# Second attention of a two-layer cross-attention block: normalising after the heads instead of before the turn, and turning one step sooner

**Profiler page.** One profiled execution on the slowest core, in us unless ns is written; L12 is line 12 of the kernel. 1 busy time (PEld: TensorE's weight loads), 2 busy tenths in 40 slices (PEclk: granted clock), 3 DMA queues, 4 the chain that ended last, 5 costly groups with the idle time before them and its releaser, 6 DMA issues.

```text
span 205.9 us, 4614 instructions; the slowest of 8 cores (205.3 to 206.0 us)
## 1 busy us (share of the span) xinstructions
PE 193.9 (94%) x1702; PEld 162.1 (79%) x1702; DVE 138.8 (67%) x301; ACT 142.6 (69%) x402; POOL 79.0 (38%) x69
## 2 busy tenths in 40 slices
PE   6799999999999999899999898899999999999994
PEld 6599778878878788787787788799876666778993
DVE  3594977615579989876958857634368988577432
ACT  2587699782778898877864765544549989568661
POOL 3205897785601747644401064200069800012200
PEclk9999999999999999999999999999999999999999
DMA  3799999995000014000003901310231000000001
GB/s 69 238 282 340 322 298 347 321 304 153 19 0 3 0 27 181 0 3 0 0 5 115 290 6 35 78 42 0 54 70 29 0 3 2 3 2 3 0 3 45
DMA packets 5714, 19.01 MB, mean 92 GB/s; under 512 B 1166, under 2 KB 2252, under 8 KB 4540
## 3 DMA queue, kind: packets, MB, share of 16 engines
q1 hardware_dynamic: 5692, 18.72, 30.1%
HBM read 16.93 MB, written 0.23 MB: 83 GB/s over the span
## 4 chain that ended last, share of the span: by engine, by line
PE 55%; ACT 12%; DVE 10%; issue 9%; POOL 5%; DMA 5%; SPq 3%; DVEq 0%; ACTq 0%; POOLq 0%
PE banks L237 13%; PE banks L223 7%; PE banks L228 6%; PE banks L224 6%; DMA wv_raw<-in_wv 5%; PE banks L641 3%; PE banks L819 3%; PE banks L791 3%; PE banks L1143 3%; ACT d_probs L1259 3%; SPq L424 3%; ACT b_probs L883 3%; PE banks L805 2%; POOL wk_lo L411 2%; PE banks L1174 2%
## 5 line engine op out<-in xcount | busy, mean ns | idle before, releaser
L883 ACT ACTIVATE b_probs<-banks,b_neg_max 112x375 f32<-112x375 f32 x32 | 18.0, 572 | 3.7 <-DVE b_neg_max L871 3.7
L277 POOL TENSOR_TENSOR ln_rstd<-ln_var_eps,minus_half 112x1 f32<-112x1 f32 (+1 forms) x7 | 4.3, 616 | 41.2 <-DVE ln_var_eps L263 41.2
L237 PE MATMUL banks<-ctxT,wk_hi 128*128 128x378 f32 x60 | 18.7, 366 | 0.4 <-ACT b_probs L883 0.3
L1259 ACT ACTIVATE d_probs<-banks,d_neg_max 112x375 f32<-112x375 f32 x32 | 18.1, 578 | 0.1
L894 DVE TENSOR_SCALAR b_probs<-b_probs,b_rsums 112x375 f32<-112x375 f32 x32 | 17.6, 590 | 0.6
L237 PE MATMUL banks<-wv_hi,ctxT 128*126 128x512 f32 (+1 forms) x54 | 16.4, 364 | 0.0
L1247 DVE TENSOR_REDUCE d_neg_max<-banks 112x2 f32<-112x750 f32 x16 | 15.0, 937 | 1.8 <-PE banks L1143 1.4
L871 DVE TENSOR_REDUCE b_neg_max<-banks 112x2 f32<-112x750 f32 x16 | 14.9, 931 | 0.6 <-PE banks L791 0.2
L843 ACT ACTIVATE b_k_hi<-banks 128x378 fp32r<-128x378 f32 x16 | 7.8, 489 | 8.7 <-PE banks L237 8.6
L237 PE MATMUL banks<-ctxT,wk_lo 128*128 128x378 f32 x40 | 13.4, 335 | 0.0
L819 PE MATMUL banks<-b_probsT,b_v 126*64 126x112 f32 x192 | 12.7, 267 | 0.6 <-ACT b_probsT L904 0.5
(11 more groups left out here) (175 smaller groups left out, 623.9 us busy)
## 6 DMA issues: line engine op xcount, KB each, us to landing
wp_raw<-in_wp SPq DMA_DIRECT2D x1, 2048.0 KB, 25.8
w_raw<-in_w SPq DMA_DIRECT2D x2, 1024.0 KB, 7.7
wk_raw<-in_wk SPq DMA_DIRECT2D x4, 256.0 KB, 6.1
wv_raw<-in_wv SPq DMA_DIRECT2D x2, 512.0 KB, 10.1
wk_raw<-in_wk SPq DMA_DIRECT2D x1, 1024.0 KB, 15.2
wv_raw<-in_wv SPq DMA_DIRECT2D x1, 1024.0 KB, 18.4
wo<-in_wo SPq DMA_DIRECT2D x1, 1024.0 KB, 21.7
wq_raw<-in_wq SPq DMA_DIRECT2D x1, 1024.0 KB, 24.7
```

Of the source, the lines that this page charges most:

```text
L237: ins = nc.tensor.matmul(out, c if turned else w, w if turned else c, start=(i == 0), stop=(i == len(passes) - 1))
L883: nc.scalar.activation(k.b_P[:, 2 * (w % B_BUFS) + j, 0:S], k.bank[2 * p + j][0:N, 0:S], ACT.Exp, bias=k.b_nm[:, p, j:j + 1], accum_out=k. ...
L1259: nc.scalar.activation(k.d_P[:, i % 2, 2 * half + j, 0:S], k.bank[2 * half + j][0:N, 0:S], ACT.Exp, bias=k.d_nm[:, half, j:j + 1], accum_o ...
```

**Starting point.**

- time, median of 2 runs: 209.38 us (208.52 to 210.24)
- time of the profiled execution: 207.97 us
- its span on the slowest core: 206.0 us (205.3 to 206.0 over 8 cores)
- busy: TensorE, VectorE, ScalarE, GpSimd: 193.9, 138.8, 142.6, 79.0 us
- granted TensorE clock: 0.997 to 1.0 of full speed
- chain that ended last: TensorE, ScalarE, VectorE: 55%, 12%, 10% of the span

**Task.**

```python
x = _attn(_ln(x, g1, b1), _ln(x, g1, b1), Wq1, Wk1, Wv1, Wo1, bo1) + x
x = _attn(_ln(x, g2, b2), context, Wq2, Wk2, Wv2, Wo2, bo2) + x      # the second attention
x = _geglu_ff(_ln(x, g3, b3), Wp, bp, Wf, bf) + x

def _attn(xq, xc, Wq, Wk, Wv, Wo, bo):      # 16 heads of 64
    q = (xq @ Wq).reshape(B, N, HEADS, D_HEAD)
    k = (xc @ Wk).reshape(B, S, HEADS, D_HEAD)
    v = (xc @ Wv).reshape(B, S, HEADS, D_HEAD)
    scores = jnp.einsum('bnhd,bshd->bhns', q, k) * scale
    attn = jax.nn.softmax(scores, axis=-1)
    out = jnp.einsum('bhns,bshd->bnhd', attn, v).reshape(B, N, HEADS * D_HEAD)
    return out @ Wo + bo
```

**Modification.** The probabilities are no longer normalised before they are turned. Two matmuls against the identity turn the reciprocal sums of both heads and repeat them over the 64 rows of a head, in a free part of the bank that the heads are written to; VectorE copies this to SBUF and multiplies the heads with it. ScalarE rounds that product from SBUF, and VectorE takes the low part later in the step. The turn in step w is of step w-2 and the heads are of step w-3, in every step of the loop, where the last two steps had an order of their own. The value projections of the second batch entry stand at steps 6, 7, 8, 10, 11 and 13 instead of 7, 8, 9, 11, 12 and 13. Two of nine clock-keeping matmuls at the start are dropped, and GpSimd adds the bias row of the first batch entry ahead of a norm step. The diff is complete but for the declarations of semaphores:

```diff
@@ -149,7 +149,9 @@
     k.ln_st, k.ln_mv, k.ln_rs = stay("ln_stats", [N, B, 6]), stay("ln_mean_var", [N, B, 2]), stay("ln_rstd", [N, B])
     k.ln_ve, k.half = stay("ln_var_eps", [N, B]), stay("minus_half", [N, B])
     k.a_nm, k.a_sm, k.a_rc = [stay(f"a_{n}", [N, 2, 2, 4]) for n in ("neg_max", "sums", "rsums")]
-    k.b_nm, k.b_sm, k.b_rc = [stay(f"b_{n}", [N, 2, 2]) for n in ("neg_max", "sums", "rsums")]
+    k.b_nm, k.b_sm = [stay(f"b_{n}", [N, 2, 2]) for n in ("neg_max", "sums")]
+    k.b_rc = stay("b_rsums", [N, 4, 2])
+    k.b_o, k.b_rT = stay("b_oT", [128, N]), stay("b_rsums_turned", [128, N])
     k.d_nm, k.d_sm, k.d_rc = stay("d_neg_max", [N, 2, 2]), stay("d_sums", [N, B, H]), stay("d_rsums", [N, H])
     k.warm = stay("warm", [1, 2])
 
@@ -493,9 +495,9 @@
             nc.gpsimd.tensor_copy(hi, raw).then_inc(k.hi_pool, 1)
         lo(w)
 
-    def add_row(r, row):
-
-        for b in range(B):
+    def add_row(r, row, first=0, last=B):
+
+        for b in range(first, last):
             pool.wait_ge(k.ln_normed, B * r + b + 1)
             nc.gpsimd.tensor_tensor(k.x[:, b, :], k.x[:, b, :], k.rows[:, row, :], ALU.add).then_inc(k.x_biased, 1)
 
@@ -513,12 +515,13 @@
     lo("ctx1", "wo2a", "wo2b")
     lo("wk3", "wv3", "wp0", "wp1", "wp2", "wp3", "wfa", "wfb")
     norm_pool(nc, pool, k, 2, 0)
-    pool.wait_ge(k.b_norm, B_STEPS)
+    pool.wait_ge(k.b_rcp, B_STEPS)
     hi_lo("wq3")
     pool.wait_ge(k.b_av, U * B)
     nc.gpsimd.memset(k.d_P[:, :, :, S:SP].rearrange("p q j n -> p (q j) n"), 0.0).then_inc(k.pad3_set, 1)
+    add_row(2, 2, 0, 1)
     norm_pool(nc, pool, k, 2, 1)
-    add_row(2, 2)
+    add_row(2, 2, 1)
     d_pool_value_biases(nc, pool, k)
     pool.wait_ge(k.ln_lo, 4 * B)
     for b in range(B):
@@ -720,7 +723,7 @@
 Q_BANK = [6] + [7] * (U - 1)
 AHEAD = 3
 K_BANK = [4, 2, 0, 4, 5] + [2 * ((n - AHEAD + 1) % 2) for n in range(5, B_STEPS)]
-V_STEP = {7: 6, 8: 7, 9: 8, 11: 9, 12: 10, 13: 11}
+V_STEP = {6: 6, 7: 7, 8: 8, 10: 9, 11: 10, 13: 11}
 V_BANK = [1, 3, 1, 2, 3, 0] + [2 * ((w + 1) % 2) + 1 for w in V_STEP]
 
 B_PROJECT = {9: (0, 0, 4), 12: (0, 4, 8), 14: (1, 0, 2), 15: (1, 2, 3), 16: (1, 3, 6), 17: (1, 6, 7), 18: (1, 7, 8)}
@@ -794,7 +797,7 @@
 
 
 def b_tensor_turn(nc, pe, k, w):
-    pe.wait_ge(k.b_norm, w + 1)
+    pe.wait_ge(k.b_exp, 2 * w + 2)
     if w == 0:
         pe.wait_ge(k.pad2_set, 1)
         pe.wait_ge(k.b_kl_done, 5)
@@ -812,7 +815,11 @@
     pe.wait_ge(k.b_pt_act, w + 1)
     pe.wait_ge(k.b_pt_dve, w + 1)
     pe.wait_ge(k.b_v_out, 2 * NS * t + NS * (u // 4 + 1))
-    pe.wait_ge(k.b_ol_done, w)
+    pe.wait_ge(k.b_rcp, w + 1)
+    pe.wait_ge(k.b_o_out, w)
+    for j in range(2):
+        nc.tensor.matmul(k.bank[6][64 * j:64 * j + 64, 128:128 + N], k.b_rc[:, w % 4, j:j + 1].to_broadcast([N, DH]),
+                               k.ident[0:N, 0:N], start=True, stop=True, tile_position=(0, 64 * j))
     for s in range(NS):
         for j in range(2):
             h = 2 * u + j
@@ -884,15 +891,10 @@
                              accum_out=k.b_sm[:, p, j:j + 1]).then_inc(k.b_exp, 1)
 
 
-def b_vector_norm(nc, dve, k, w):
+def b_vector_rsums(nc, dve, k, w):
     p = w % 2
     dve.wait_ge(k.b_exp, 2 * w + 2)
-    nc.vector.reciprocal(k.b_rc[:, p, :], k.b_sm[:, p, :]).then_inc(k.b_rcp, 1)
-    dve.wait_ge(k.b_rcp, w + 1)
-    for j in range(2):
-        at = k.b_P[:, 2 * (w % B_BUFS) + j, 0:S]
-        ins = nc.vector.tensor_scalar(at, at, k.b_rc[:, p, j:j + 1], None, ALU.mult)
-    ins.then_inc(k.b_norm, 1)
+    nc.vector.reciprocal(k.b_rc[:, w % 4, :], k.b_sm[:, p, :]).then_inc(k.b_rcp, 1)
 
 
 def b_scalar_turned(nc, act, k, w):
@@ -914,13 +916,21 @@
 
 
 def b_scalar_heads(nc, act, k, w):
-    act.wait_ge(k.b_av, w + 1)
-    nc.scalar.activation(k.b_oh[:, w % U, :], k.bank[6][:, 0:N], ACT.Copy).then_inc(k.b_oh_done, 1)
+    act.wait_ge(k.b_o_out, w + 1)
+    nc.scalar.activation(k.b_oh[:, w % U, :], k.b_o[:, :], ACT.Copy).then_inc(k.b_oh_done, 1)
 
 
 def b_vector_heads(nc, dve, k, w):
+    dve.wait_ge(k.b_av, w + 1)
+    nc.vector.tensor_copy(k.b_rT[:, :], k.bank[6][:, 128:128 + N]).then_inc(k.b_rT_out, 1)
+    dve.wait_ge(k.b_rT_out, w + 1)
+    dve.wait_ge(k.b_ol_done, w)
+    nc.vector.tensor_tensor(k.b_o[:, :], k.bank[6][:, 0:N], k.b_rT[:, :], ALU.mult).then_inc(k.b_o_out, 1)
+
+
+def b_vector_heads_lo(nc, dve, k, w):
     dve.wait_ge(k.b_oh_done, w + 1)
-    nc.vector.tensor_tensor(k.b_ol[:, w % U, :], k.bank[6][:, 0:N], f32(k.b_oh[:, w % U, :]), ALU.subtract
+    nc.vector.tensor_tensor(k.b_ol[:, w % U, :], k.b_o[:, :], f32(k.b_oh[:, w % U, :]), ALU.subtract
                             ).then_inc(k.b_ol_done, 1)
 
 
@@ -1323,7 +1333,7 @@
 
 def tensor_program(nc, pe, k):
     pe.wait_ge(k.ident_set, 2)
-    keep_clock(nc, k, 7, 9)
+    keep_clock(nc, k, 7, 7)
     for b in range(B):
         norm_turn(nc, pe, k, 0, b)
     keep_clock(nc, k, 7, 4)
@@ -1368,10 +1378,10 @@
     b_tensor_queries(nc, pe, k, 1)
     b_tensor_keys(nc, pe, k, AHEAD)
     for w in range(B_STEPS):
-        if 3 <= w < B_STEPS - 1:
-            b_tensor_turn(nc, pe, k, w - 3)
-        if 4 <= w < B_STEPS - 1:
-            b_tensor_heads(nc, pe, k, w - 4)
+        if w >= 2:
+            b_tensor_turn(nc, pe, k, w - 2)
+        if w >= 3:
+            b_tensor_heads(nc, pe, k, w - 3)
         b_tensor_scores(nc, pe, k, w)
         if 1 <= w < B_STEPS - AHEAD:
             b_tensor_keys(nc, pe, k, w + AHEAD)
@@ -1381,9 +1391,6 @@
             b_tensor_queries(nc, pe, k, w + 2)
         if w in B_PROJECT:
             b_tensor_project(nc, pe, k, w)
-        if w >= B_STEPS - 2:
-            b_tensor_heads(nc, pe, k, w - 3)
-            b_tensor_turn(nc, pe, k, w - 2)
 
     d_tensor_keys(nc, pe, k, 0)
     d_tensor_keys(nc, pe, k, 1)
@@ -1515,16 +1522,14 @@
     between = {2: ["wo2a"], 3: ["wo2b"], 4: ["wk3", "wv3"], 5: ["wp0"], 6: ["wp1"], 7: ["wp2"], 8: ["wp3"], 9: ["wfa"],
                10: ["wfb"], 11: ["w1a"], 12: ["w1b"]}
     for w in range(B_STEPS):
-        if 3 <= w < B_STEPS - 1:
-            b_scalar_turned(nc, act, k, w - 3)
-        if 4 <= w < B_STEPS - 1:
-            b_scalar_heads(nc, act, k, w - 4)
+        if w >= 2:
+            b_scalar_turned(nc, act, k, w - 2)
+        if w >= 3:
+            b_scalar_heads(nc, act, k, w - 3)
         if 2 <= w < U - 1:
             b_scalar_queries(nc, act, k, w + 1)
         for weights in between.get(w - 1, ()):
             weight_hi(nc, act, k, weights)
-        if w == B_STEPS - 1:
-            b_scalar_heads(nc, act, k, w - 3)
         if w + AHEAD < B_STEPS:
             b_scalar_keys(nc, act, k, w + AHEAD)
         if w == 0:
@@ -1534,10 +1539,6 @@
         b_scalar_exps(nc, act, k, w)
         if w in V_STEP and w != max(V_STEP):
             b_scalar_values(nc, act, k, V_STEP[w])
-        if w == B_STEPS - 2:
-            b_scalar_heads(nc, act, k, w - 3)
-        if w >= B_STEPS - 2:
-            b_scalar_turned(nc, act, k, w - 2)
     d_scalar_keys(nc, act, k, 0)
     d_scalar_keys(nc, act, k, 1)
     b_scalar_turned(nc, act, k, B_STEPS - 2)
@@ -1635,42 +1636,38 @@
     b_vector_queries(nc, dve, k, 1)
     b_vector_keys(nc, dve, k, AHEAD)
     for w in range(B_STEPS):
-        if 3 <= w < B_STEPS - 1:
-            b_vector_turned(nc, dve, k, w - 3)
-        if 4 <= w < B_STEPS - 1:
-            b_vector_heads(nc, dve, k, w - 4)
+        if w >= 2:
+            b_vector_turned(nc, dve, k, w - 2)
+        if w >= 3:
+            b_vector_heads(nc, dve, k, w - 3)
         if 2 <= w < U - 1:
             b_vector_queries(nc, dve, k, w + 1)
-        if w == B_STEPS - 1:
-            b_vector_maxima(nc, dve, k, w)
-        if w >= B_STEPS - 2:
-            b_vector_norm(nc, dve, k, w - 1)
-        if w < B_STEPS - 1:
-            b_vector_maxima(nc, dve, k, w)
+        b_vector_maxima(nc, dve, k, w)
+        if w >= 3:
+            b_vector_heads_lo(nc, dve, k, w - 3)
         if 1 <= w < B_STEPS - AHEAD:
             b_vector_keys(nc, dve, k, w + AHEAD)
         if w == 0:
             b_vector_queries(nc, dve, k, 2)
-        if 0 < w < B_STEPS - 2:
-            b_vector_norm(nc, dve, k, w - 1)
-        if w >= B_STEPS - 2:
-            b_vector_turned(nc, dve, k, w - 2)
-        if w >= B_STEPS - 2:
-            b_vector_heads(nc, dve, k, w - 3)
+        if w > 0:
+            b_vector_rsums(nc, dve, k, w - 1)
         if w == 12:
             add_to_x(nc, dve, k, 1, 0, k.bank[7], k.b_y_mm, 1, B + 1)
         if w == 13:
             norm_stats(nc, dve, k, 2, 0)
         if w == 14:
             norm_apply(nc, dve, k, 2, 0)
-    b_vector_norm(nc, dve, k, B_STEPS - 1)
+    b_vector_rsums(nc, dve, k, B_STEPS - 1)
     b_vector_turned(nc, dve, k, B_STEPS - 2)
     b_vector_heads(nc, dve, k, B_STEPS - 3)
+    b_vector_heads_lo(nc, dve, k, B_STEPS - 3)
     b_vector_turned(nc, dve, k, B_STEPS - 1)
     d_vector_keys(nc, dve, k, 0)
     b_vector_heads(nc, dve, k, B_STEPS - 2)
+    b_vector_heads_lo(nc, dve, k, B_STEPS - 2)
```

(5 more changed lines are left out.)

**Forecast.** TensorE was taken to set the pace in the second attention. Matmuls 3.9, minus idle returned 1.6 and 0.5, plus latency 0.3, gave +2.1 us, shaded to +1.6: 211.0 us, range 208.2 to 213.3.

**Effect.** Run time went up by 1.5%.

| | before | after |
|---|---|---|
| time, median | 208.59 us (10 runs) | 211.47 us (11 runs) |
| ratio after to before, 95% interval | | 1.0147 (1.0109 to 1.0186) |
| time of the profiled execution | 207.97 us | 211.34 us |
| span by core in it | 205.3 to 206.0 us | 207.6 to 209.4 us |
| busy: TensorE, VectorE, ScalarE, GpSimd | 193.9, 138.8, 142.6, 79.0 us | 198.0, 130.9, 142.7, 80.2 us |

The kernel became 1.5% slower, by 3.1 us at the ratio. Runs in which the cores of a die showed a lower clock are left out of all ratios; for one experiment that left a single time, so it is judged by its stages.

A forecast was written before the change was run, and what follows sets the result against it.

The forecast's parts named there:

- Its ground: Second attention: two added matmuls a step on busy TensorE, 3.9 us, outweigh returned idle, 1.6 us in loop, 0.5 in drain.
- a cost that it had nearly missed: End of second attention: VectorE's copy and product behind the heads, about 0.28 us each, counted as 0.3 us not hidden.
- TensorE sets the pace, and VectorE's products cost only the waits they cause: Second attention: removing VectorE's products pays only through TensorE waits, 1.6 us back in the loop, some 0.5 in the drain.
- The forecast's measure of a pair of products, 1.99 us: Second attention: one step's two normalising products on VectorE filled 1.99 us of the chain where last seen.
- Turning one step sooner and spreading the values moves work and removes none: Second attention: the new order of turns and value projections moves TensorE work and removes none; no gain was counted.
- The added matmuls take a third of the heads' 0.73 us, 0.24 us a step and 3.9 us in all: Second attention, TensorE: two matmuls of the same form as the heads' six cost 0.24 us a step, 3.9 us over 16.
- Latency behind the heads costs 0.3 us at the end: End of second attention: VectorE's copy and product come ahead of the heads' readers; 0.3 us of this is not hidden.
- The lighter VectorE might spare more, so 2.1 was shaded to 1.6 us: Second attention: a less loaded VectorE may spare more waits than the rows show, so +2.1 us became +1.6 us.
- the unshaded sum of 2.1 us: Whole change: 3.9 - 1.6 - 0.5 + 0.3 = +2.1 us, before shading.
- the gain of 2.1 us: Second attention: TensorE idle expected back, 1.6 us in the loop and some 0.5 us in the drain.
- The shorter clock-keeping at the start is hidden: Kernel start: the shorter clock-keeping is hidden by the load of x; no cost was counted.

**Why the prediction was right, and which of its terms were wrong.**

The forecast was 211.0 us, a loss of 1.6 us on the 209.38 us known then; 211.47 us were measured, a loss of 3.1 us by the ratio of 1.0147. The direction was right and the size too small. Its ground held in part: by themselves the added matmuls on a full TensorE (3.10 us) do outweigh the VectorE work taken away and the new order (2.65 us), but by 0.45 us, where the forecast had 1.8 us; the rest of the loss came from a cost that it had nearly missed. **The main cause: in the second attention the change adds more than it takes away. Taking VectorE's products out and the new order bring 2.65 us; the matmuls added to a full TensorE and the copy and the product behind the heads cost 5.17 us together.** Either cost alone would have about used up the gain: with the copy and the product left out the stage took 74.37 us, with all but one pair of the matmuls left out 74.20 us, against 73.92 us before. The stage is the time from the first scores of the second attention to the feed-forward's first matmul on the low part of x; up to the last scores it is called the loop, from there on the drain. Adding the parts of the change one by one gives the account:

| part | stage after it, us | difference, us |
|---|---|---|
| kernel before | 73.92 | |
| normalising products of VectorE taken out | 71.50 | -2.42 |
| new order (turn and heads one step sooner, values moved) | 71.27 | -0.23 |
| 16 pairs of matmuls that turn the reciprocal sums | 74.37 | +3.10 |
| copy of them and product with the heads on VectorE | 76.44 | +2.07 |
| the whole change | | +2.52 |

In another order the last two differences change: the matmuls cost 2.24 us (15 of the 16 pairs) where the copy and the product are there, and these some 2.7 us where the matmuls are not.

- **TensorE sets the pace, and VectorE's products cost only the waits they cause.** Right. Without the products the kernel before won 2.42 us, although they are 17.6 us of VectorE's busy time. The forecast had 1.6 us for the loop and 0.5 us for the drain; 1.84 and 0.58 were measured. With products, three steps of the old loop took 4.43, 4.92 and 4.68 us; without, 3.75, 4.29 and 4.24 us, and the others kept their length within 0.02 us. The forecast's measure of a pair of products, 1.99 us, was the longest of 16. The seven pairs that met no subtraction of GpSimd took 0.74 us, the nine that met one 0.94 to 1.99 us, and each of the three long steps holds such a pair (kernel before, core 4; the last line is the wait in the first of these steps):

```profile
63.85 0.74 DVE L894 TENSOR_SCALAR b_probs<-b_probs,b_rsums 112x375 f32<-112x375 f32 x2
65.95 2.38 POOL L417 TENSOR_TENSOR wo_lo<-wo_raw,wo_hi 128x1024 fp32r<-128x1024 f32 x1 [11.01 <-ACT wo_hi L393]
66.88 1.99 DVE L894 TENSOR_SCALAR b_probs<-b_probs,b_rsums 112x375 f32<-112x375 f32 x2
69.81 0.37 PE L223 MATMUL banks<-xT_hi,wq_hi 128*128 128x224 f32 x1 [0.43 <-DVE b_q_lo L865]
```

So part of what the change won back may be a collision with GpSimd and not the products' own length; no run moved GpSimd alone in the kernel before.
- **Turning one step sooner and spreading the values moves work and removes none.** Right within 0.23 us. The first turn even got a new wait of 0.66 us, for the first exponentials.
- **The added matmuls take a third of the heads' 0.73 us, 0.24 us a step and 3.9 us in all.** The kind was right, the size too large: 0.19 us a step, 3.10 us without the copy and the product and less with them. The added pair does take 0.24 us from start to start, but the heads behind it then take 0.68 instead of 0.73 us. With the new order alone, where no pair stands ahead, they take 0.73 us again; so 0.05 us of the heads' time on the chain seems to belong to the change from the turns to a group of this form, and is paid once.
- **Latency behind the heads costs 0.3 us at the end.** This is the step that failed. The copy and the product cost 2.07 us with the matmuls there, 1.38 of it in the drain and 0.69 in the loop. The forecast counted two instructions of 0.28 us ahead of a rounding. It missed that the projection waits for the low part (0.61 and 0.58 us of TensorE idle), and that the low part, once taken from the bank in PSUM, now has both operands in SBUF. In the drain it then took 1.32 us instead of 0.27 us, until GpSimd's subtraction of the weights had ended. With that GpSimd work moved ahead the drain fell from 16.51 to 15.55 us and the ratio to 1.0080: the collision was worth 0.96 us. What is then left of the cost in the drain, 0.42 us above the 15.13 us without the copy and the product, is near the 0.3 us of the forecast. The loop's 0.69 us was not in the forecast at all: ScalarE's rounding of the heads waits for the product, the rounding of the next query comes after it, and TensorE's next query matmul waits for that query's low part (three steps with queries took 4.11 us, and 3.93 us without the copy and the product).
- **The lighter VectorE might spare more, so 2.1 was shaded to 1.6 us.** There was no ground for it, and the unshaded sum of 2.1 us was nearer to the stage's 2.52 us. That it came so near is in part luck: the matmuls were 0.8 us too dear in it, the copy and the product 1.8 us too cheap, and the gain of 2.1 us was 0.55 us short of the 2.65 us measured; these errors largely cancelled.
- **The shorter clock-keeping at the start is hidden.** True for most cores; whether for the slowest one, which is what is timed, stays open. With seven matmuls 14 of 264 core spans had a mean clock under 0.995, with nine 1 of 272, and the slowest core stood 1.2 us behind the median core where it had been 0.65 us. That growth is the 0.5 us between the stage's 2.52 and the ratio's 3.1 us. But in only 6 of the changed kernel's 12 runs was the slowest core one with a clock under 0.995, and with nine matmuls put back the ratio was 1.0133 (1.0095 to 1.0172), too close to 1.0147 to tell.

The same GpSimd subtraction ran beside the low parts in the kernel before too, where they read one operand from PSUM; from its timeline (start, duration, engine, line):

```profile
119.72 2.37 POOL L417 TENSOR_TENSOR wq_lo<-wq_raw,wq_hi 128x1024 fp32r<-128x1024 f32 x1
...
120.12 0.28 DVE L923 TENSOR_TENSOR b_oT_lo<-banks,b_oT_hi 128x112 fp32r<-128x112 f32 x1 [0.53 <-ACT b_oT_hi L918]
...
121.68 0.27 DVE L923 TENSOR_TENSOR b_oT_lo<-banks,b_oT_hi 128x112 fp32r<-128x112 f32 x1
```

Two low parts ran inside GpSimd's 2.37 us at their normal 0.28 and 0.27 us. After the change the one that met it ended 0.13 us after GpSimd (121.56 + 1.32 = 122.88 against 120.40 + 2.35 = 122.75 us). The Trainium skill, in "SBUF — State Buffer", section "Who interferes with whom", states that a VectorE instruction with two SBUF inputs contends with a GpSimd instruction that reads SBUF, and that one with a single SBUF input outside the two-port modes does not. These rows agree: 1.32 us with two SBUF operands, 0.28 us with one.

**What to carry to other kernels.**

Before moving work off a busy engine, find the engine that is full in that stage: here a pair of small matmuls a step on a full TensorE (3.10 us in all by themselves) outweighed 17.6 us of VectorE's busy time whose removal was worth only the 2.42 us of waits it caused. Count the latency that an eviction (a copy out of PSUM) gains at the end of a pipeline separately from the steady loop: of 2.07 us here 1.38 lay in the drain. And when an operand moves from PSUM to SBUF, look at what GpSimd does at that moment: one such meeting was worth 0.96 us. When two added costs meet on the same path, leave out each of them alone: their prices here depended on whether the other was there.

**What was not expected of the hardware.**

- The low part of the heads, 128 by 112 with both operands in SBUF, took 0.27 to 0.28 us in 15 of 16 steps and 1.32 us in the one in which it met GpSimd's subtraction of SBUF tiles; with GpSimd moved, another one took 1.09 us (118.58 to 119.67 us, where GpSimd ran until 119.53) and that one 0.28 us.
- VectorE's product of probabilities with the reciprocal sums, in place in SBUF, took 0.74 us a pair where GpSimd was not subtracting and 0.94 to 1.99 us in all nine pairs that met a subtraction of GpSimd.
- A pair of added matmuls in separate column tiles cost 0.19 us a step, not its own 0.24 us, since the group behind it became 0.05 us shorter.
